# The opening's weights in 22 half-size pieces through eight buffers, with per-piece waits and new opening orders

### What does this kernel compute?

```python
x = x + 0.5 * ffn(layernorm(x), w_gate, w_up, w_down)   # ffn: down(silu(gate) * up), 1024 hidden
x = x + attention(layernorm(x), gamma, w_qkv, w_out)    # l2-norm * gamma, 16 query and 4 key heads of 64,
                                                        # rotary positions, causal softmax, projection
x = x + 0.5 * ffn(layernorm(x), w_gate, w_up, w_down)   # the same ffn weights again
```

### Which lines change?

The loop and the ending are the same. In the opening the weights go in 22 pieces of 512 elements to a partition (256 KB) through eight buffers of half the former size in the same place, in a new sequence; `w_qkv` is cut in columns, so that a third of it is whole with two pieces. The identity matrix is loaded ahead of the first weights. TensorE waits for a piece where its product first uses it. All compute engines have new opening lists.

```diff
+STAGE, STAGES = 512, 8
-        w_in = [sig(f"w_in{i}") for i in range(4)]
+        w_in = [sig(f"w_in{i}") for i in range(STAGES)]
...
-        pieces = [piece(w, dst, (every, every, h)) for h in halves for w, dst in ((w_gate, gate_w), (w_up, up_w))]
-        pieces += [piece(w_down, down_w, (every, h, every)) for h in chunk_halves]
...
+        names = [("gate", 0), ("up", 0), ("gate", 1), ("up", 1), ("down", 0), ("gate", 2), ("up", 2), ("down", 1),
+                 ("gate", 3), ("up", 3), ("down", 2), ("down", 3)]
+        names += [("qkv", n) for n in range(KC * QKV // STAGE)] + [("out", n) for n in range(OC // 2)]
+        pieces = [piece(*name) for name in names]
+        ON_POOL = [("down", n) for n in range(PAIRS)] + [("out", n) for n in range(OC // 2)]
...
             sp.dma_start(x2[:], rows(x, 0)).then_inc(x0_loaded, 16)
+            sp.dma_start(eye_sb[:], eye).then_inc(eye_in, 16)
             for i, (src, _, _) in enumerate(pieces):
-                if i >= 4:
-                    sp.wait_ge(*lo_done(i - 4))
+                if i >= STAGES:
+                    sp.wait_ge(*lo_done(i - STAGES))
...
 GpSimd, opening
-            powers(), hidden_lo(), split_lo(4), powers(), split_lo(5), hidden_lo(), hidden_lo(), hidden_lo()
-            powers(True), split_lo(10), split_lo(11), row_add("opening", 0, 0), row_add("opening", 0, 1)
+            powers(), split_lo(4), hidden_lo(), split_lo(7), hidden_lo(), powers(), split_lo(10), split_lo(11)
+            hidden_lo(), hidden_lo(), powers(True), hidden_lo(), split_lo(18), split_lo(19)
+            row_add("opening", 0, 0), row_add("opening", 0, 1), row_add("opening", 0, 2), row_add("opening", 1, 0)
+            split_lo(20), split_lo(21), row_add("opening", 1, 1), hidden_lo()
...
 ScalarE, opening
-            split_hi(0), normal_rows(x2), x_hi(xf_t), split_hi(1), split_hi(2), tanh(), split_hi(3), hidden_hi()
-            tanh(), split_hi(4), tanh(), hidden_hi(), split_hi(5), normal_rows(x_in), split_hi(6), split_hi(7)
-            tanh(), hidden_hi(), hidden_hi(), x_hi(xf_t), split_hi(8), split_hi(9), tanh(), split_hi(10), keep_x1()
-            normal_rows(x1_next, True), tanh(), x_hi(xa_t), split_hi(11), q_hi(0, 0), hidden_hi(), q_hi(0, 1)
+            split_hi(0), normal_rows(x2), split_hi(1), split_hi(2), x_hi(xf_t), split_hi(3), split_hi(4)
+            split_hi(5), tanh(), split_hi(6), tanh(), hidden_hi(), split_hi(7), split_hi(8), split_hi(9)
+            split_hi(10), hidden_hi(), split_hi(11), tanh(), tanh(), hidden_hi(), normal_rows(x_in), hidden_hi()
+            split_hi(12), x_hi(xf_t), split_hi(13), split_hi(14), split_hi(15), split_hi(16), tanh(), split_hi(17)
+            split_hi(18), split_hi(19), keep_x1(), normal_rows(x1_next, True), hidden_hi(), x_hi(xa_t), tanh()
+            split_hi(20), q_hi(0, 0), split_hi(21), q_hi(0, 1), k_hi(0), tanh(), hidden_hi(), q_hi(1, 1), q_hi(1, 0)
...
 VectorE, opening
-            statistics(x2), split_lo(0), x_lo(xf_t), split_lo(1), gate_product(), up_product(), gate_product()
-            up_product(), split_lo(2), first_statistics(), split_lo(3), gate_product(), up_product(), split_lo(6)
-            split_lo(7), gate_product(), up_product(), x_lo(xf_t), split_lo(8), split_lo(9)
-            ffn_residual(x1_next, x2), attention_statistics(), gate_product(), unit_shift(), up_product()
-            gate_product(), x_lo(xa_t), up_product()
+            statistics(x2), x_lo(xf_t), split_lo(0), split_lo(1), split_lo(2), gate_product(), up_product()
+            split_lo(3), gate_product(), up_product(), split_lo(5), split_lo(6), split_lo(8), split_lo(9)
+            first_statistics(), gate_product(), up_product(), gate_product(), up_product(), split_lo(12), x_lo(xf_t)
+            split_lo(13), split_lo(14), ffn_residual(x1_next, x2), attention_statistics(), gate_product()
+            unit_shift(), up_product(), split_lo(15), split_lo(16), split_lo(17), x_lo(xa_t), gate_product()
+            up_product()
...
 TensorE
+                if c["Q"] < ROW_JOBS:
+                    weight("qkv", KC * i + KC - 1)
...
+            def weight(kind, n):
+                semaphore, count = lo_done(names.index((kind, n)))
+                pe.wait_ge(semaphore, turn.at(semaphore, count))
...
-            keep_warm(3)
-            pe.wait_ge(eye_in, turn.at(eye_in, 16))
-            keep_warm(3), x_transposes("ff")
-            pe.wait_ge(w_lo, turn.at(w_lo, 1))
-            gate()
-            pe.wait_ge(w_lo, turn.at(w_lo, 2))
-            up(), gate(), up()
-            pe.wait_ge(w_lo, turn.at(w_lo, 3))
-            gate()
-            pe.wait_ge(w_lo_pool, turn.at(w_lo_pool, 1))
-            down()
+            keep_warm(5), x_transposes("ff"), gate(), up(), gate(), up(), down(), gate(), up(), down(), gate(), up()
+            x_transposes("ff"), down(), down(), gate(), up(), gate(), x_transposes("xa"), up(), qkv(0, 0), qkv(0, 1)
```

More of the change, by code:

```diff
@@ L224, in build @@
         dve_own, pool_own = sig("dve_own", DVE_OWN), sig("pool_own", POOL_OWN)
-        def piece(w, dst, part, k=None):
-            return w[part], [d[part] for d in dst], k
-        every, width = slice(None), QKV // 2
-        halves = [slice(0, HID // 2), slice(HID // 2, HID)]
-        chunk_halves = [slice(0, HID // P // 2), slice(HID // P // 2, HID // P)]
-        pieces = [piece(w, dst, (every, every, h)) for h in halves for w, dst in ((w_gate, gate_w), (w_up, up_w))]
-        pieces += [piece(w_down, down_w, (every, h, every)) for h in chunk_halves]
@@ L235, in build, with piece @@
[L235 to L241, removed]
+        every = slice(None)
+        def piece(kind, n):
+            if kind in ("gate", "up"):
+                w, dst = (w_gate, gate_w) if kind == "gate" else (w_up, up_w)
+                part, k = (every, every, slice(2 * P * n, 2 * P * (n + 1))), None
+            elif kind == "qkv":
+                w, dst, k = w_qkv, qkv_w, n % KC
+                part = (every, slice(k, k + 1), slice(STAGE * (n // KC), STAGE * (n // KC + 1)))
+            else:
+                w, dst = (w_down, down_w) if kind == "down" else (w_out, out_w)
+                part, k = (every, slice(2 * n, 2 * n + 2), every), None
+            return w[part], [d[part] for d in dst], k
@@ L243, in lo_done @@
+        names = [("gate", 0), ("up", 0), ("gate", 1), ("up", 1), ("down", 0), ("gate", 2), ("up", 2), ("down", 1),
[3 more added lines that the diff above has]
+        ON_POOL = [("down", n) for n in range(PAIRS)] + [("out", n) for n in range(OC // 2)]
         def lo_done(i):
-            before = sum(j <= i for j in ON_POOL)
@@ L246, in lo_done @@
-            return (w_lo_pool, before) if i in ON_POOL else (w_lo, i + 1 - before)
+            before = sum(name in ON_POOL for name in names[:i + 1])
+            return (w_lo_pool, before) if names[i] in ON_POOL else (w_lo, i + 1 - before)
         def stage(i):
             _, a, n = pieces[i][0].shape
-            return probs[:, i % 4].rearrange("p g k -> p (g k)")[:, 0:a * n].rearrange("p (a n) -> p a n", a=a)
+            first = STAGE * (i % STAGES)
+            return probs[:].rearrange("p b g k -> p (b g k)")[:, first:first + STAGE].rearrange("p (a n) -> p a n", a=a)
@@ L262, in _ @@
             sp.dma_start(x2[:], rows(x, 0)).then_inc(x0_loaded, 16)
+            sp.dma_start(eye_sb[:], eye).then_inc(eye_in, 16)
             for i, (src, _, _) in enumerate(pieces):
-                if i >= 4:
-                    sp.wait_ge(*lo_done(i - 4))
[L266 to L269, removed]
+                if i >= STAGES:
+                    sp.wait_ge(*lo_done(i - STAGES))
+                sp.dma_start(stage(i), src).then_inc(w_in[i % STAGES], 16)
+                if names[i] == ('down', 2):
                     sp.dma_start(gamma_sb[:], gamma).then_inc(gamma_in, 16)
                     sp.dma_start(x_in[:], rows(x, 1)).then_inc(x_loaded, 16)
-                if i == W_QKV - 1:
-                    sp.dma_start(rope_sb[:], rope[:, 0:2 * SEQ].rearrange("p (s n) -> p s n", s=2)).then_inc(rope_in, 16)
+                if names[i] == ("qkv", 3):
                     sp.dma_start(rope_rows[:], rope[:, 2 * SEQ:].rearrange("p (t s f) -> p t s f", t=NT, s=2)
                                  ).then_inc(rope_in, 16)
+                if names[i] == ("qkv", 5):
+                    sp.dma_start(rope_sb[:], rope[:, 0:2 * SEQ].rearrange("p (s n) -> p s n", s=2)).then_inc(rope_in, 16)
                     sp.dma_start(mask_sb[:], mask).then_inc(x_sent, 16)
@@ L452, in _ @@
             c["T0"] = -1
-            powers(), hidden_lo(), split_lo(4), powers(), split_lo(5), hidden_lo(), hidden_lo(), hidden_lo()
-            powers(True), split_lo(10), split_lo(11), row_add("opening", 0, 0), row_add("opening", 0, 1)
-            row_add("opening", 0, 2), row_add("opening", 1, 0), row_add("opening", 1, 1), hidden_lo(), hidden_lo()
+            powers(), split_lo(4), hidden_lo(), split_lo(7), hidden_lo(), powers(), split_lo(10), split_lo(11)
```

(73 more changed lines are left out.)

### What did one profiled run look like?

How to read it: one execution, slowest core, us unless ns; L and a number is a source line. 1 busy time by engine, 2 the same in 40 slices (tenths; PEclk the granted TensorE clock), 3 DMA queues, 4 the chain that set the end, 5 groups by cost and what they waited for, 6 DMA issues and landing times.

```text
span 577.5 us, 13669 instructions
## 1 busy us (share of the span) xinstructions
PE 556.5 (96%) x4364; PEld 528.7 (92%) x4364; DVE 419.9 (73%) x1207; ACT 379.5 (66%) x1013; POOL 373.2 (65%) x410
## 2 busy tenths in 40 slices
PE   7779999999999999999999999999999999899997
PEld 4778999999999999999999999999999999789997
DVE  3686986859867695867867697767868698698533
ACT  4543893479836896379935897368934897479422
POOL 1645562886849775795839875697749877545322
PEclk9897999999999999999999999999999999999999
DMA  7340000250005200160004300070003400000001
GB/s 227 115 132 2 2 1 20 70 151 2 20 18 151 67 18 0 55 182 0 18 18 117 101 17 1 21 200 15 18 18 87 131 0 0 19 1 2 1 1 37
DMA packets 28090, 29.70 MB, mean 51 GB/s; under 512 B 2976, under 2 KB 25888, under 8 KB 28064
## 3 DMA queue, kind: packets, MB, share of 16 engines
q1 hardware_dynamic: 28064, 29.37, 18.3%
HBM read 8.39 MB, written 2.10 MB: 18 GB/s over the span
## 4 chain that ended last, share of the span: by engine, by line
PE 77%; DVE 7%; SPq 5%; issue 4%; ACT 2%; POOL 2%; DMA 2%; POOLq 0%; ACTq 0%; DVEq 0%
PE bank L979 51%; PE bank L988 9%; PE bank L1113 6%; PE bank L1083 5%; SPq L296 3%; PE bank L1108 3%; PE bank L1079 2%; SPq L285 2%; DVE hid L860 1%; DVE q_t L754 1%; ACT hid L602 1%; DMA q_t<-rotated 1%; DMA eye_sb<-in_eye 1%; POOL out_lo L342 1%; DVE qkv_lo L675 1%
## 5 line engine op out<-in xcount | busy, mean ns | idle before, releaser
L427 POOL TENSOR_TENSOR probs<-probs,inv_sum 128x512 f32<-128x512 f32 (+1 forms) x64 | 93.9, 1470 | 54.0 <-DVE inv_sum L828 53.9
L570 ACT ACTIVATE probs<-probs,neg_max 128x128 f32<-128x128 f32 (+1 forms) x256 | 113.2, 450 | 3.9 <-DVE neg_max L818 3.7
L436 POOL TENSOR_TENSOR hid_lo<-hid,hid_hi 128x512 fp32r<-128x512 f32 x64 | 82.8, 1298 | 33.7 <-ACT hid_hi L610 33.0
L979 PE MATMUL bank<-xf_t_hi,gate_hi 128*128 128x256 f32 x256 | 75.1, 293 | 6.9 <-DVE gate_lo L673 3.8
L979 PE MATMUL bank<-down_hi,hid_hi 128*128 128x256 f32 x256 | 72.9, 285 | 1.3 <-POOL hid_lo L436 1.2
L979 PE MATMUL bank<-xf_t_hi,up_hi 128*128 128x256 f32 x256 | 72.9, 285 | 0.0
L979 PE MATMUL bank<-down_hi,hid_lo 128*128 128x256 f32 x256 | 71.8, 280 | 0.0
L979 PE MATMUL bank<-xf_t_hi,up_lo 128*128 128x256 f32 x256 | 71.8, 280 | 0.0
L979 PE MATMUL bank<-down_lo,hid_hi 128*128 128x256 f32 x256 | 71.8, 280 | 0.0
L979 PE MATMUL bank<-xf_t_lo,up_hi 128*128 128x256 f32 x256 | 71.8, 280 | 0.0
L979 PE MATMUL bank<-xf_t_lo,gate_hi 128*128 128x256 f32 x256 | 71.6, 280 | 0.0
(11 more groups left out here) (142 smaller groups left out, 1809.3 us busy)
## 6 DMA issues: line engine op xcount, KB each, us to landing
q_t<-rotated SPq DMA_DIRECT2D x96, 128.0 KB, 2.6
k_t<-rotated_k SPq DMA_DIRECT2D x48, 128.0 KB, 2.6
x_in<-in_x SPq DMA_DIRECT2D x7, 256.0 KB, 2.7
out<-y_out SPq DMA_DIRECT2D x7, 256.0 KB, 2.1
probs<-in_w_qkv SPq DMA_DIRECT2D x4, 384.0 KB, 3.7
probs<-in_w_gate SPq DMA_DIRECT2D x2, 512.0 KB, 6.7
probs<-in_w_up SPq DMA_DIRECT2D x2, 512.0 KB, 7.6
probs<-in_w_down SPq DMA_DIRECT2D x2, 512.0 KB, 4.5
```

What stands on the lines that cost most here:

```text
L427: nc.gpsimd.tensor_tensor(part, part, inv_sum[:, slot].unsqueeze(2).broadcast_to([P, GROUP, keys]), ALU.mult).then_inc(p_done, 1)
L436: nc.gpsimd.tensor_tensor(hid_lo[:, slot].rearrange("p c n -> p (c n)"), hid[:, slot], hid_hi[:, slot].rearrange("p c n -> p (c n)").bitca ...
L570: last = nc.scalar.activation(part, part, ACT.Exp, bias=neg_max[:, slot, g:g + 1], scale=-1.0, accum_out=row_sum[:, slot, g:g + 1])
L979: last = nc.tensor.matmul(dst, a[x], b[y], start=start and i == 0, stop=stop and i == 2, skip_group_check=shared)
```

### What were the times without the change?

| | |
|---|---|
| median of 3 runs | 579.7 us (578.04 to 580.93) |
| the profiled execution | 579.26 us, its span 577.5 us |
| busy over the span | PE 96%, PEld 92%, DVE 73%, ACT 66%, POOL 65% |
| mean granted TensorE clock | 0.991 of full speed |
| from the start to 93.5 us | PE busy 81.52 us, DVE 67.77, ACT 54.68, POOL 47.84; granted clock 0.95 |
| 93.5 to 173 us | PE busy 78.42 of 79.50 us; granted clock 1.00 |
| read from device memory | 8.39 MB in all |

### Faster or slower?

Run time went down by 1.1%.

The median after is 573.51 us (573.07 to 573.75, 5 runs), before 579.98 us in the same runs (578.04 to 580.93). The ratio is 0.9889, with a 95% interval of 0.9868 to 0.9910: 6.5 us or 1.1% faster. The profiled execution took 573.65 us, its span is 571.9 us.

The account below looks back on a forecast made before the run. The change acts only in the opening; TensorE bounds the loop behind it, so savings reach the end nearly whole. 3.0 + 0.7 + 0.7 - 0.6 = 3.8 us gives 575.9 us, 572.0 to 579.6 us in 8 of 10 cases.

Parts of the forecast that it names:

- The stall for the gate weights: Opening, TensorE's 3.8 us wait for the low part of the gate weights' second half: half-size piece removes most, 3.0 us.
- the lowered clock behind it: Opening, granted clock 0.77 from 20 to 25 us after the gate-weight wait: perhaps 0.7 us of slow matmuls goes.
- The start: Kernel's start: ScalarE's first split at half size, about 0.5 us less, and an earlier piece; 0.7 us gain in all.
- the change leaves that chain, so I keep this wait and the half clock after it: Behind the first ffn's residual: TensorE's 3.2 us wait for the attention's normalised rows and the slow clock after it stay.
- The clock: Behind TensorE's wait for the attention's rows: granted clock stays at 0.50 from 45 to 50 us, no gain counted.
- What is given back: Opening: ten added pieces cost fixed time on three engines, and VectorE, nearly full behind 50 us, returns part; 0.6 us.
- The risk named for the slower side: Before the attention's low part: qkv splits stretched beside GpSimd's w_out splits, chain 2.7 us longer, time 583.8 us; slower 0.10.

### Why was the prediction right on the direction and the early part, and too small?

The main cause of the measured outcome, 6.5 us or 1.1%, is the order of two jobs on VectorE and GpSimd, not the size or number of the pieces. With those two orders alone, in the old kernel with its 12 pieces and four buffers, the median was 572.48 us, ratio 0.9882, against 573.51 us and 0.9889 of the whole change; with the pieces cut in two and eight buffers alone it was 578.77 us, ratio 0.9987 (0.9972 to 1.0003). Inside the new kernel only the GpSimd order was tested: with its two first splits of `w_out` put back beside the row-factor chain the median was 577.01 us, 3.5 us more. That VectorE's order made the early part of the gain there too is argued from the two runs on the old kernel.

- **The stall for the gate weights.** The prediction took TensorE's 3.8 us wait for the low part of the gate weights' second half as the main term, 3.0 us, and 0.7 us for the lowered clock behind it. The wait went, and in the traces the stretch from the first gate product to the first ffn's residual fell from 24.72 to 22.01 us, 2.7 us. The place was right, the 3.7 us too much by 1.0 us. The means was not the half size: moving that one split ahead of VectorE's first gate product, where no GpSimd operation held it, took the median from 575.46 us (the old kernel with only the GpSimd order changed) to 572.48 us, with whole pieces, and halving the pieces in the old order left a wait of 3.4 us. Half-size splits are held as well: in the trace after, three splits of the gate and up weights took 1.77 or 1.78 us in place of 0.68, but TensorE no longer waits for them.
- **The start.** 0.7 us were forecast for an earlier first gate product; the traces show 0.29 us (11.59 to 11.30 us), one execution each. Over all traces the term looks larger: in the six with the old order at the start the product began at 11.57 to 12.59 us, in the two with the new one at 10.42 and 11.30 us. So the gain is there, and its size, from 0.3 to about 1.2 us (the difference of the two means), stays open. The low part of the transposed rows began 0.89 us earlier (10.80 to 9.91 us), but the first gate split now stands behind it and ends at 11.20 us.
- **The step that failed: "the change leaves that chain, so I keep this wait and the half clock after it".** It was said of the chain of statistics, powers and row scaling behind the residual, and of TensorE's 3.2 us wait at its end. The chain's operations were indeed kept, but its first row-factor operation had taken 2.32 us in place of 0.16, held by GpSimd's 2.36 us split of `w_out`. The new GpSimd list has another job at that place, and since that job's input is not ready, GpSimd is idle while the chain runs. The prediction had noted that the gate split took 3.02 us beside a GpSimd split and did not look for the same here. With only a wait added that keeps GpSimd's split behind the row shift, the old kernel took 575.46 us in place of 579.13: 3.7 us. In its trace the chain is 2.2 us shorter, which is the one operation, and the stretch behind it 2.5 us, at full clock.
- **The clock.** It was forecast to stay at 0.50 from 45 to 50 us; it is 1.00. With three matmuls on zeros in the old gap, and nothing else, the clock stayed full, the stretch from row shift to first rotary product fell from 7.74 to 5.29 us, and the median fell by 1.4 us. So the clock is a cost of its own in the old kernel, and with the gap shortened from 3.2 to 1.4 us it stayed full. In the new kernel its worth is less certain: with the `w_out` splits put back, one trace had 0.71 of the clock from 40 to 45 us and no longer stretch behind the row shift (6.33 against 6.32 us).
- **What is given back.** 0.6 us were set for it. The risk named for the slower side, three splits of `w_qkv` just ahead of the attention's low part that are held by GpSimd's splits of `w_out`, came true in part: they took 3.11 us, about 1.1 us more than three of 0.68. It was a low part of hidden values on GpSimd (39.35 to 40.71 us) that ran beside them; the first `w_out` split began at 40.67 us. TensorE waited 1.1 us for the attention's low part; the stretch from row shift to rotary product is 6.32 us, against 5.27 us where only GpSimd's wait was added. The later part of the opening grew by another 1.2 us (50.48 to 51.67 us); with the old lists it was 50.48 us with the two orders and 50.33 to 50.51 us in the other traces, with the new lists and the `w_out` splits put back 51.78 us. So it goes with the new lists; which job of them costs it is not known, as no run changed them alone.

By the traces the terms are, in us: 0.3 for the start, 2.7 for the stall, 2.2 for the chain and 2.5 for the clock, less 1.0 for the held `w_qkv` splits and 1.2 for the later part. That is 5.5 us, or 5.4 unrounded, at the loop's begin, against a forecast of 3.8 us. The chain and the clock behind it, 4.6 us together, stood at nothing in the forecast. Most of that was hidden by other errors: the stall with its clock was set 1.0 us too high and the start 0.4 us (by this pair of traces), and what is given back 1.6 us too low. The time, 573.5 us, lies inside the range of 572.0 to 579.6 us and 2.4 us below the likeliest case. That it came this close is in part luck.

### What carries over to other kernels?

Before a change of order is priced, look in the timeline for operations that take far longer than their like, small ones above all: a 2.32 us operation on two numbers to a partition was worth 2.2 us on the longest chain, and nothing in the list of waits names it: TensorE's wait is put down to ScalarE, at the end of the chain. Put a GpSimd operation that isn't urgent behind the small VectorE chain that is; a single wait did that here, in the old kernel, and was worth 3.7 us. And test a bundle's parts apart: here the half-size pieces and eight buffers, taken alone, changed nothing that ten runs can show.

### What did the runs show of the hardware that was not expected?

A VectorE operation with its operands in the state buffer was held until the GpSimd operation beside it had ended, if that one had begun first; this reading rests on durations. Timeline of the kernel before:

```profile
30.59 1.60 POOL L436 TENSOR_TENSOR hid_lo<-hid,hid_hi 128x512 fp32r<-128x512 f32 x1 [1.29 <-ACT hid_hi L610]
...
30.97 0.67 DVE L860 SCALAR_TENSOR_TENSOR hid<-hid,bank 128x512 f32<-128x512 f32 x1
```

The gate split that took 3.02 us began at 18.43 us, beside a GpSimd operation that ended at 20.36 us; the 1.93 us up to there and the 1.09 us behind it are its length, and the same split alone took 1.23 us. A VectorE operation with one operand in a PSUM bank was not held: the one above ran 0.67 us, its length elsewhere too (0.69), inside a GpSimd operation that lasted from 30.59 to 32.19 us. The Trainium skill, page SBUF — State Buffer, section Who interferes with whom, states this as an exclusive lock held for the whole instruction, for VectorE operations with two inputs in the state buffer and for those in a two-port mode, which it says `tensor_scalar` can enter when its operands meet the mode's conditions. The traces agree: with the splits beside the chain the `tensor_scalar` on two numbers to a partition took 1.20 us in place of 0.17.

In the traces before and after, TensorE's granted clock fell to half behind gaps of 3.2 and 3.8 us (0.50 from 44.5 to 48.5 and from 22.65 to 25.8 us) and stayed full behind one of 1.4 us; with GpSimd's wait added it stayed full behind 1.1 us. With the pieces alone cut in two it fell behind gaps of 2.1 and 2.4 us too: 0.67 of full speed from 35 to 40 us and 0.70 from 45 to 50 us. How far it falls varies between executions of one kernel: in the ten with the `w_out` splits put back, with a 3.5 us gap in the one trace, the mean granted clock was 0.991 to 0.997 and the time 578.93 to 574.95 us. The two kernels with no gap over 1.7 us behind their first product, the kernel after and the one with the two orders alone, kept 0.997 to 1.00, and their runs lay within 0.7 and 1.7 us. A long gap alone does not make the times spread: the kernel with GpSimd's wait still had one of 3.7 us, for the gate weights, and its four runs had 0.997 and lay within 0.8 us.
